# Expert results read back with at most two reads under way instead of eight

### Which function is being tuned?

```python
# first FFN: E=8 experts, K=2 chosen; second FFN: E=32, K=4 chosen
topv, topi = lax.top_k(gates, K)
masked = masked / (masked.sum(axis=-1, keepdims=True) + EPS)
def step(acc, p):
    wg_e, wu_e, wd_e, g_e = p
    y = _silu(xf @ wg_e) * (xf @ wu_e) @ wd_e
    return (acc + y * g_e[:, None], None)
routed, _ = lax.scan(step, jnp.zeros_like(xf), (wg, wu, wd, masked.T))
...
x = x + jnp.tanh(g_ffn[0]) * _L0_ffn_ref(_layernorm(x, axis=-1), ...)
x = x + jnp.tanh(g_xattn[1]) * _L1_xattn_ref(_layernorm(x, axis=-1), ctx_1024, ...)
x = x + jnp.tanh(g_ffn[1]) * _L1_ffn_ref(_layernorm(x, axis=-1), ...)
```

### What was edited?

Before the read of tile t (from the third tile on) is issued, the SP queue waits for the read of tile t - 2 to have landed.

```diff
                 sp.wait_ge(y_out[f], 16 * F.packed)
                 for t in range(NT):
+                    if t >= 2:
+                        sp.wait_ge(in_yk[f][t - 2], 16)
                     sp.dma_start(yk[f][:, t, :, :].rearrange("p k d -> p (k d)"), by_token[:, t]).then_inc(in_yk[f][t], 16)
```

### What does the profiler show before the change?

One profiled execution on the slowest core, in us unless ns is written; L12 is line 12 of the kernel. 1 busy time (PEld: TensorE's weight loads), 2 busy tenths in 40 slices (PEclk: granted clock), 3 DMA queues, 4 the chain that ended last, 5 costly groups with the idle time before them and its releaser, 6 DMA issues.

```text
span 383.9 us, 5964 instructions
## 1 busy us (share of the span) xinstructions
PE 296.3 (77%) x1555; PEld 232.1 (60%) x1559; DVE 248.7 (65%) x809; ACT 170.6 (44%) x511; POOL 110.4 (29%) x123
## 2 busy tenths in 40 slices
PE   2985657879998999992699067789999999999400
PEld 1874445568895777771277045547888887877200
DVE  4899879656563233332984867676777787877357
ACT  2658646643334554440157202125677755554100
POOL 1110310200404424444221000416555106666500
PEclk9996668999999999997599557889999999999855
DMA  8790000495201211123993000103222102222295
GB/s 256 275 406 18 0 0 3 174 435 198 57 1 47 72 47 44 56 70 118 402 410 112 0 0 0 56 2 96 84 83 85 43 1 97 84 83 87 93 353 193
DMA packets 15311, 44.50 MB, mean 116 GB/s; under 512 B 3120, under 2 KB 9520, under 8 KB 14640
## 3 DMA queue, kind: packets, MB, share of 16 engines
q1 hardware_dynamic: 9200, 30.67, 21.1%
q0 software_dynamic: 4608, 12.59, 10.3%
q10 hardware_dynamic: 1472, 0.87, 0.9%
HBM read 34.68 MB, written 9.44 MB: 115 GB/s over the span
## 4 chain that ended last, share of the span: by engine, by line
PE 61%; DVE 25%; DMA 5%; issue 3%; ACT 2%; POOL 2%; DVEq 0%; SPq 0%; ACTq 0%; POOLq 0%
PE bank L1147 47%; PE bank L1144 11%; DVE xr L1042 4%; PE bank L1367 3%; DMA space<-results 3%; DVE amq L700 2%; DMA space<-in_ctxt 2%; POOL results L446 2%; DVE stats L675 1%; DMA results<-space,result_i 1%; DVE space L744 1%; DVE space L751 1%; DVE space L793 1%; DVE space L984 1%; DVE topi L839 1%
## 5 line engine op out<-in xcount | busy, mean ns | idle before, releaser
L1147 PE MATMUL bank<-space 128*128 (+4 forms) x650 | 156.0, 379 | 1.7 <-DVE space L774 1.0
L1147 PEld LDWEIGHTS bank<-space 128*128 128x128 f32 (+1 forms) x650 | 107.5, 181 | 25.8 <-issue 3.3
L439 POOL DMA_INDIRECT space<-ln_rows,token_i x48 | 45.8, 955 | 116.8 <-DVE token_i L903 63.4
L1144 PE MATMUL bank<-cst,space 128*128 128x128 f32 (+1 forms) x285 | 56.0, 286 | 21.4 <-DVE space L991 9.4
L1013 DVE SCALAR_TENSOR_TENSOR space<-space,keep,bank 128x256 f32 x86 | 41.3, 480 | 41.0 <-PE bank L1147 35.0
L446 POOL DMA_INDIRECT results<-space,result_i x48 | 46.8, 976 | 52.2 <-DVE space L1013 49.8
L1144 PEld LDWEIGHTS bank<-cst,space 128*128 128x128 f32 (+1 forms) x285 | 37.6, 145 | 38.0 <-DVE space L991 14.0
L578 ACT ACTIVATE space<-space 128x128 f32<-128x128 f32 x63 | 19.5, 309 | 39.4 <-DVE space L1028 39.4
L1147 PE MATMUL bank<-space,lnT 128*128 128x256 f32 (+1 forms) x128 | 35.9, 410 | 0.0
L596 ACT COPY space<-space 128x256 f32 x86 | 35.4, 412 | 0.1
L1028 DVE TENSOR_SCALAR space<-bank 128x256 f32<-128x256 f32 x63 | 26.7, 424 | 13.5 <-PE bank L1147 10.6
(11 more groups left out here) (182 smaller groups left out, 357.4 us busy)
## 6 DMA issues: line engine op xcount, KB each, us to landing
space<-in_w SPq DMA_DIRECT2D x1, 6528.0 KB, 19.4
space<-in_w SPq DMA_DIRECT2D x1, 6144.0 KB, 19.6
space<-results SPq DMA_DIRECT2D x8, 512.0 KB, 7.5
space<-in_gu SPq DMA_DIRECT2D x1, 3520.0 KB, 11.3
ln_rows<-ln SPq DMA_DIRECT2D x8, 256.0 KB, 11.0
space<-results SPq DMA_DIRECT2D x8, 256.0 KB, 4.9
space<-in_dn0a SPq DMA_DIRECT2D x1, 1408.0 KB, 15.7
xr<-in_x SPq DMA_DIRECT2D x4, 256.0 KB, 6.0
```

The source lines that it names most:

```text
L439: nc.gpsimd.indirect_dma_start(xg[:, j % RING, :], None, ln_rows[f], bass.IndirectOffsetOnAxis(ap=token_i[:, j:j + 1], axis=0)).then_inc(i ...
L1144: return nc.tensor.transpose(dst, src, idn)
L1147: return nc.tensor.matmul(dst, lhsT, rhs, start=start, stop=stop)
```

### How long did it take before?

| what | value |
|---|---|
| median of 3 runs | 387.68 us |
| the profiled execution: its own time, span | 385.69 us, 383.9 us |
| TensorE matmul busy | 296.3 us (77%) |
| VectorE busy | 248.7 us (65%) |
| chain that ended last, by engine | PE 61%, DVE 25%, DMA 5% |
| the same, by line | DVE xr L1042 4%, DMA space<-results 3% |
| reads of results, first FFN | 8 of 256 KB, median 4.9 us from issue to landing |
| reads of results, second FFN | 8 of 512 KB, median 7.5 us from issue to landing |
| weighted adds (L1042) | 48, 19.7 us, mean 478 ns; idle before them 14.4 us for the reads |

### What was expected?

Only the read back and VectorE's adds run there, VectorE nearly saturated at the end. End -0.6 to +0.8 us, first FFN 0 to +0.5: sum -0.6 to +1.3, likeliest +0.1, giving 387.8 us, range 386.6 to 389.5.

### What happened to the run time?

Slower: a run takes 1.1% more time than it did.

The kernel with at most two reads under way takes 390.77 us (389.95 to 392.22, 6 runs), the kernel before 386.41 us (385.76 to 388.43, 6 runs: the three known at the prediction and three more). The ratio is 1.0108, 95% interval [1.0072, 1.0143], so the kernel is slower by 4.2 us. Predicted were 387.8 us, 0.1 us above the 387.68 us known then, with 389.5 us as the upper end of the range.

What follows compares the result with a forecast made beforehand.

Steps and rivals of the forecast that it cites:

- The turnaround of a read: After the last FFN: each read takes 3.25 us from issue to landing, so odd tiles land every 3.25 us plus wait's reaction.
- Supply against demand: After the last FFN: VectorE uses up a pair of tiles in 3.26 us, supply matches; -0.6 to +0.8 us.
- The output stores: At the kernel's end: stores are issued later, but the last one follows the last add as before; no size given.
- The first FFN: Half-size reads turn around in about 2.8 us, VectorE asks for a pair every 2.9 us; 0 to +0.5 us.
- the weight load: 6144 KB behind the first FFN's reads: issue moves from 183.01 to about 188.5, lands near 208, first user 224; nothing waits.
- The rival named for slower: Both FFNs: one-by-one reads take 0.7 us more, three turns each exposed, about 391 us; chance of slower by over 0.5% 0.15.

### Why was the prediction wrong?

The forecast was no change, 387.8 us in a range of 386.6 to 389.5. Measured were 390.77 against 386.41 us, ratio 1.0108 [1.0072, 1.0143]. The forecast counted from the 387.68 us known then, so it was +0.1 us, and +4.2 us came. The main cause is the read back after the second FFN: two reads of 512 KB under way bring a pair of tiles every 4.1 to 4.5 us, and the last pair after 5.3 us, while VectorE adds a pair in 3.26 us. VectorE waits 5.0 us for the tiles after the first instead of 1.5 us, and the end of the kernel is one chain of reads. With the limit of two after the second FFN alone the kernel took 390.74 against 386.95 us, ratio 1.0095 [1.0062, 1.0128]; after the first FFN alone 386.25 us, ratio 0.9975 [0.9946, 1.0004]; with three reads under way after the second FFN 387.27 us, ratio 1.0003 [0.9974, 1.0031].

- **The turnaround of a read, the step that failed.** The prediction took 3.25 us, the time of the very first read, for every later one, and put the odd tiles (numbered from 0) at 368.6, 371.9, 375.2 and 378.5. Shifted by the 2.0 us by which this trace is late, that is 370.6, 373.9, 377.2 and 380.5; they landed at 370.6, 375.1, 379.2 and 384.6. The first read has no other read ahead of it. With one read under way at a time the reads took 3.14 to 3.42 us, but for the last one beside the stores, 3.92 us (kernel 398.47 against 387.41 us, one run each), so 3.25 us is the size of a lone read. Issued behind another read that is still under way, a read mostly takes longer: 4.13 to 4.48 us for the odd tiles of this trace ahead of the last, up to 4.83 us in the kernel with the stores held. The read of tile 2 is the exception, with at most 3.35 us. The three turns cost 4.48 + 4.13 + 5.33 - 3 x 3.25 = 4.2 us more than was put into the sum, and the stage from the last write of the results to the end grew by 3.8 us.
- **Why a lone read takes 3.2 us.** In the trace before the second tile came 1.3 us after the first, with reads waiting behind it, so 512 KB are moved in about 1.3 us, and 1.9 us of a lone read are not covered by the data at that rate (an estimate from these two rows). The Trainium skill, DMA: Bandwidth & Descriptors, section Anatomy of one DMA — SWDGE (gpsimd) path, fits about 2.0 us plus the bytes over 436 GB/s, for DMAs that GpSimd issues. An estimate by that page is 2.0 + 1.2 = 3.2 us for 512 KB, and the traces agree at 3.14 to 3.42 us for reads issued by SP. If two reads under way shared nothing, both would keep this time; the measured 4.13 to 4.48 us decide against that.
- **Supply against demand, right in kind, wrong in size.** The comparison was the right one and left no margin: 3.25 us against 3.26 us. From the first issue to the last landing, eight tiles took 26.6 us with one read under way, 18.6 us with two and 15.3 us with three. Of each sum 3.1 to 3.3 us are the first read, which every variant has; the seven tiles after it came every 3.35, 2.18 and 1.71 us, against 1.63 us that VectorE takes for one. A stage balanced to 0.01 us on paper shows every error of the supply in full, and the range should have reached further to the slow side.
- **The output stores, missed.** The prediction had them issued later but without effect, as the last store follows the last add. The last store does. But the stores of the first tiles are held back behind the reads on SP's queue and then issued one after another from 379.61 on (371.08 in the kernel before), right behind the last read, which is on the path: it took 5.33 us. With the limit after the second FFN alone that read took 5.51 us, and with the stores held until it had landed 3.98 us, and the wait before the last adds fell from 2.27 to 0.74 us; that kernel took 389.83 us, ratio 1.0071 [1.0039, 1.0102], an interval that overlaps the one without the hold. The read had been issued ahead of all stores on the same queue and was slowed by them all the same. The Trainium skill, DMA: Bandwidth & Descriptors, section Two DMAs through the same engine are not ordered, states that within one queue of one DMA engine descriptors start in order but are pipelined. The trace agrees in that a store issued later overlaps the earlier read and lengthens it (5.51 against 3.98 us); how the two share an engine no run here shows.
- **The first FFN, right.** Reads of 256 KB turn around in 2.6 to 2.8 us, inside the 2.9 us after which VectorE asks for the next pair, since the layer norm lies between its adds. (The rows that the prediction names for the 2.9 us don't give it: they have 2.45 us from 182.77 to 185.22. The pairs after these do, with adds from 185.22, 188.14 and 191.06 on in the trace before.) With the limit the adds of the second pair followed those of the first after 2.46 us instead of 2.45, and the weight load, issued 5.3 us later against the first read, held up nothing: the kernel with this half alone is not slower.
- **The rival named for slower.** The prediction's strongest way to end slower had 0.7 us more for each read and 391 us, near the measured time. That is partly luck: it spread the cost over six turns in both stages, which is 4.2 us and would give 391.9 us if all were exposed, as it says; it was three turns of 0.9 to 2.1 us more, all in the last stage. Nor is it the issuing one by one that costs: three under way are issued so too, and that kernel is not slower.

What stays open is why most reads take 1 us more with one other under way than alone, and why the stores behind the last read cost it 1.4 to 1.5 us there but only 0.5 to 0.8 us when it is the sole read under way (3.92 us). Over 8 us of the stage the DMA engines moved 246 GB/s and were busy 85% of the time, against 373 GB/s at 99% before, so there was idle time, and less was moved per busy time (289 against 376 GB/s). No run separates the two reads' own sharing of engines from a slower memory access.

### What carries over to other kernels?

When a limit is put on transfers under way, compare the time in which the consumer uses up what they bring with the turnaround under that very load, not with the time of the first transfer, which has nothing ahead of it. One more under way can be worth the whole loss (three instead of two: ratio 1.0003 instead of 1.0095). A median time to landing that falls is no sign of a faster supply: it fell from 7.5 to 4.2 us here while the tiles came later. Waits put on an issuing queue also hold what stands behind them, and what was held can then come in a bunch beside the most critical transfer, as the output stores did here.

### What did the runs show of the hardware?

- A 512 KB read from DRAM to SBUF took 3.14 to 3.42 us alone. In the chains of three kernels with two under way the reads ahead of the last took 4.04 to 4.83 us, while the third read took at most 3.35 us in the kernel after. The last one took 5.33 and 5.51 us with output stores of 128 KB issued behind it, and 3.98 us without.
- Over 8 us, two reads under way gave 246 GB/s and a full queue, stores included, 373 GB/s; the traffic per busy time of the engines was lower as well, 289 against 376 GB/s (330 with one read under way).
- A wait on SP for a DMA's landing costs next to nothing in itself: the next read was issued 0.02 us after the landing in the chain.
